# Exponentials as the stationary operand of the value product, three shared score banks, and FFN loads and token steps spread over the weight chunks

## The diff under test

- The value product has the exponentials as the stationary operand: four matmuls of 128x128 weights (one for each 128 queries) with 65 moving columns (64 values and one of ones), in place of one with 512 columns. The output has queries on the partitions and takes one bank (`OV`) for all groups; a group waits until the one before it is normalised.
- A group is normalised by one VectorE reciprocal of 128x4 and one multiply of 128x256; ScalarE's logarithm and exponential of 64x512 each are gone.
- The scores have three banks (`RB`). A bank is lent to a projection of queries and keys, and in the second attention's end to a transpose, and is then given back; `E` has eight buffers. ScalarE alone empties the projections made in the loop.
- The causal attention's end has no transposes. The other attention's has them ahead of its output projection: 8 matmuls of 128 columns and two evictions by ScalarE for each of 16 token blocks.
- In the FFNs the loads of tokens and residuals and the stores go out one at a time between weight chunks, and the normalising, maximum, scale and rounding of a token block go to four successive chunks.

The diff, cut to its core:

```diff
+PROJECT_AT = ((4, 4), (5, 3), (6, 3), (7, 3), (8, 3))
+
+
+def loop_plan(causal):
+
+
+    nb = len(b_tiles(causal))
+    nt = NPAIR * nb
+    begin, free = {}, {}
+    mm, ev = p_due(causal)
+    for c in range(2, NPAIR):
+        for k in range(8):
+            its = [i for i in range(nb) for (k2, _, _) in mm[i] if k2 == k]
+            out = [i for i in range(nb) for (k2, _) in ev[i] if k2 == k]
+            begin[(c - 2) * nb + its[0]] = ("P", c, k)
+            free[(c - 2) * nb + out[-1] + 2] = ("P", c, k)
+    if not causal:
+        for i, due in enumerate(end_due(False)):
+            for tt in due:
+                for h in range(2):
+                    begin[(NPAIR - 1) * nb + i + 2 * h] = ("T", tt, h)
+                    free[(NPAIR - 1) * nb + i + 2 * h + 2] = ("T", tt, h)
+    bank = {("S", u): u for u in range(3)}
+    scores, nxt = [[] for _ in range(nt)], 3
+    for t in range(nt):
+        if t in begin:
+            bank[begin[t]] = bank["S", t]
+        elif nxt < nt:
+            bank["S", nxt] = bank["S", t]
+            scores[t].append((nxt, ("S", t)))
+            nxt += 1
+        if t in free and nxt < nt:
+            bank["S", nxt] = bank[free[t]]
+            scores[t].append((nxt, free[t]))
+            nxt += 1
+    return bank, scores, {v: k for k, v in begin.items()}
+
+
+def value_due(causal):
+
+
+    tiles, ends = b_tiles(causal), last_tiles(causal)
+    kts = [kt for c in range(NPAIR) for (_, _, kt) in (tiles if c + 1 < NPAIR else ends)]
+    out, norm, v, soonest = [[] for _ in kts], {}, 0, 0
+    for t in range(len(kts)):
+        while v <= t and len(out[t]) < 2:
+            if kts[v] == 0:
+                if t < max(v + 2, soonest):
+                    break
+            out[t].append(v)
+            v += 1
+            if v < len(kts) and kts[v] == 0:
+                norm[t + 1] = v
+                soonest = t + 3
+    out[-1] += range(v, len(kts))
+    return out, norm
 
 
...
         for k in range(8):
-            for ic in range(NIC):
-                mm[16 * k + 6 + ic].append((k, ic, 1))
+            for i in range(4):
+                mm[16 * k + 5 + i].append((k, 2 * i, 2))
             for h in range(2):
-                ev[16 * k + 14 + h].append((k, h))
+                ev[16 * k + 11 + h].append((k, h))
...
-    E = [sb("E%d" % i, [128, 512], BF16) for i in range(4)]
-    lnd = sb("lnd", [128, 512], F32)
-    rec = [sb("rec%d" % i, [128, 512], F32) for i in range(2)]
+    E = [sb("E%d" % i, [128, 512], BF16) for i in range(NE)]
...
-    SB = (PA[:, 0:512], PA[:, 512:1024])
+    RB = (PA[:, 0:512], PA[:, 512:1024], PA[:, 1024:1536])
+    OV = PA[:, 1536:1808].rearrange("p (j d) -> p j d", j=4)
     OB = (PA[:, 1024:1536], PA[:, 1536:2048])
...
-        first, by = {"stat": (1, 1), "quant": (8, 5), "turn": (11, 5)}[step]
+        first, by = {"stat": (3, 1), "norm": (8, 5), "peak": (9, 5), "scale": (10, 5), "quant": (11, 5),
+                     "turn": (13, 5)}[step]
...
+
+                        pe.wait_ge(S["aread"], n.now("slot"))
+                        taken(f, 14)
+                    elif before[0] == "S":
+                        pe.wait_ge(S["exp"], exp0 + before[1] + 1)
+                    elif before[0] == "P":
+                        taken(f, 8 * before[1] + before[2])
+                    else:
+                        pe.wait_ge(S["otEv"], 2 * before[1] + before[2] + 1)
                     q, k = QK[c % 3][hl], QK[c % 3][2 + hl]
                     edge = causal and kt >= 4 * qb
                     rows = 65 if hl == 0 else 128
-                    mm = pe.matmul(SB[t % 2][:, c0:512], k[0:rows, kt * 128:(kt + 1) * 128],
+                    to = RB[bank_of["S", t]]
+                    mm = pe.matmul(to[:, c0:512], k[0:rows, kt * 128:(kt + 1) * 128],
                                    q[0:rows, qb * 512 + c0:qb * 512 + 512],
                                    start=True, stop=not edge, skip_group_check=True)
                     if edge:
-                        mm = pe.matmul(SB[t % 2][:, c0:c0 + 128], ident[:, :], diagk[:, :],
+                        mm = pe.matmul(to[:, c0:c0 + 128], ident[:, :], diagk[:, :],
                                        start=False, stop=True, skip_group_check=True)
                     mm.then_inc(S["sB"], 1)
 
-                def value(t, group):
+                def value(t):
                     c, i = divmod(t, nb)
                     hl, qb, kt = (tiles if c + 1 < NPAIR else ends)[i]
-                    c0 = first_col(qb, kt)
                     pe.wait_ge(S["exp"], exp0 + t + 1)
                     if kt == 0:
-                        if group >= 2:
-                            pe.wait_ge(S["norm"], norm0 + group - 1)
-                        taken(n.now("burst") - 1)
-                        if group < 2:
-                            taken(n.now("burst") - 2)
+                        g = n.now("group")
+                        n.up("group")
+                        if g:
+                            pe.wait_ge(S["norm"], norm0 + g)
+                        else:
+                            taken(f, 15)
+                    j0 = first_col(qb, kt) // 128
                     last = kt == (4 * qb + 3 if causal else NTT - 1)
-                    pe.matmul(OB[group % 2][:, c0:512], Vc[:, kt, c, 64 * hl:64 * hl + 128],
-                              E[t % 4][:, c0:512], start=(kt == 0), stop=last,
-                              skip_group_check=True).then_inc(S["pv"], 1)
+                    for j in range(j0, 4):
+                        mm = pe.matmul(OV[:, j, 0:65], E[t % NE][:, j * 128:(j + 1) * 128],
+                                       V4[:, kt, 2 * c + hl, 0:65], start=(kt == 0 and j == 0),
+                                       stop=last, skip_group_check=True)
+                    mm.then_inc(S["pv"], 1)
+
+                def turn_heads(tt, h):
+
+                    if tt % 4 == 0 and h == 0:
+                        pe.wait_ge(S["norm"], norm0 + 8 * NPAIR - 6 + tt // 2)
+                    if tt < 12:
+                        t = began["T", tt, h]
+                        pe.wait_ge(S["exp"], exp0 + t + 1)
+                        to = RB[bank_of["T", tt, h]]
+                    else:
+                        if 2 * tt + h >= 27:
+                            pe.wait_ge(S["otEv"], 2 * tt + h - 2)
+                        to = RB[(2 * tt + h) % 3]
+                    for m in range(4):
+                        at = 512 * h + 128 * m
+                        mm = pe.matmul(to[:, m * 128:(m + 1) * 128], O3[:, tt, at:at + 128], ident[:, :],
+                                       start=True, stop=True, skip_group_check=True)
+                    mm.then_inc(S["otTr"], 1)
...
+                n["group"] = 0
+                for u in range(3):
+                    score(u, None)
                 for t in range(nt):
                     c, i = divmod(t, nb)
-                    if (tiles if c + 1 < NPAIR else ends)[i][2] == 0:
-                        group += 1
-                    if t + 2 < nt:
-                        score(t + 2)
-                    value(t, group)
+                    for (u, before) in scores[t]:
+                        score(u, before)
+                    for u in vdue[t]:
+                        value(u)
                     if c + 1 == NPAIR:
-                        for (tt, m0, m1) in edue[i]:
-                            join(tt, m0, m1)
+                        for h in range(2):
+                            for tt in edue[i - 2 * h] if not causal and i >= 2 * h else ():
+                                turn_heads(tt, h)
+                        m = 0
+                        for r, k in PROJECT_AT:
+                            for tt in edue[i - r] if not causal and i >= r else ():
+                                project(tt, m, m + k)
+                            m += k
...
-                def logarithm(g, pv):
-
-                    hl = (g // 4) % 2 if g // 8 + 1 < NPAIR else g % 2
-                    act.wait_ge(S["pv"], pv0 + pv)
-                    if g:
-                        act.wait_ge(S["rec"], rec0 + g)
-                    if g >= 2:
-                        act.wait_ge(S["norm"], norm0 + g - 1)
-                    lo, hi = 64 * hl, 64 * (1 - hl)
-                    act.activation(lnd[lo:lo + 64, :], OB[g % 2][hi:hi + 64, :], AF.Ln).then_inc(S["lnd"], 1)
-
-                def inverse(g):
-                    hl = (g // 4) % 2 if g // 8 + 1 < NPAIR else g % 2
-                    lo = 64 * hl
-                    act.wait_ge(S["lnd"], n.up("lnd"))
-                    act.activation(rec[g % 2][lo:lo + 64, :], lnd[lo:lo + 64, :], AF.Exp,
-                                   scale=-1.0).then_inc(S["rec"], 1)
-
-                for k in range(16):
-                    n["bank%d" % k] = k % 2 if k >= 8 else k // 4
+                                       bank[64 * h:64 * h + 64, :], AF.Copy).then_inc(S["qkA"], 1)
+
```

(143 more changed lines are left out.)

198 lines of the change are left out of this document (102 added, 96 removed).

## What the kernel has to compute

```python
x = L0_attn_a_x                                   # (8, 2048, 1024) float32
x = x + attn_a(layernorm(x), gamma, beta, w_qkv)  # causal, 16 heads of 64
x = x + ffn(layernorm(x), w_gate, w_up, w_down)
x = x + attn_b(layernorm(x), w_qkv, w_proj, b_proj)  # not causal, with a projection
x = x + ffn(layernorm(x), w_gate, w_up, w_down)
# attn: softmax(q k^T / 8) v, head by head
# ffn:  silu(bit(x, w_gate)) * bit(x, w_up), then bit(., w_down); inner size 4096
# bit(x, w): x rounded to 8 bits by each token's largest value, w to {-1, 0, 1} times its mean magnitude
```

## Where the time went without the edit

| | us |
|---|---|
| median of 3 runs | 3678.4 |
| lowest, highest | 3674.22, 3686.1 |
| the profiled execution (slowest core) | 3758.6 |
| its cores | 3651.4 to 3758.6 |
| TensorE busy in it | 3243.2 (86%) |
| VectorE | 2270.0 (60%) |
| ScalarE | 1863.1 (50%) |
| GpSimd | 448.3 (12%) |

### Profiler output for the unedited kernel

How to read it: one execution, slowest core, us unless ns; L and a number is a source line. 1 busy time by engine, 2 the same in 40 slices (tenths; PEclk the granted TensorE clock), 3 DMA queues, 4 the chain that set the end, 5 groups by cost and what they waited for, 6 DMA issues and landing times.

```text
span 3758.6 us, 53851 instructions; the slowest of 8 cores (3651.4 to 3758.6 us)
## 1 busy us (share of the span) xinstructions
PE 3243.2 (86%) x14240; PEld 1285.2 (34%) x14240; DVE 2270.0 (60%) x3064; ACT 1863.1 (50%) x3262; POOL 448.3 (12%) x413
## 2 busy tenths in 40 slices
PE   4888788886899999986878888888978999999998
PEld 2322233323344444433322222222233334344443
DVE  4575667774568564633787777777833657464441
ACT  3678655566335343322237777777863334242320
POOL 0211588890000000000000000000000000000000
PEclk9988998887899999997989999999999878888887
DMA  6554455564444445554000000000123334443534
GB/s 186 191 157 146 132 174 170 168 179 151 163 147 167 164 165 174 172 183 148 6 6 7 1 7 7 7 1 1 24 82 144 133 129 141 157 146 124 174 125 155
DMA packets 121786, 442.82 MB, mean 118 GB/s; under 512 B 15264, under 2 KB 15520, under 8 KB 121120
## 3 DMA queue, kind: packets, MB, share of 16 engines
q1 hardware_dynamic: 81808, 292.57, 23.0%
q0 software_dynamic: 39696, 146.82, 13.3%
HBM read 395.16 MB, written 58.72 MB: 121 GB/s over the span
## 4 chain that ended last, share of the span: by engine, by line
PE 62%; DVE 12%; issue 10%; ACT 8%; DMA 6%; POOL 1%; SPq 1%; DVEq 0%; ACTq 0%; POOLq 0%
PE PA L694 9%; PE PB L694 9%; PE PA L520 8%; PE PA L540 7%; PE PA L735 7%; PE PA L467 6%; PE PB L735 6%; PE PB L492 5%; DVE mx L1185 3%; ACT E L941 3%; PE PB L460 2%; PE PB L577 2%; ACT sil L990 1%; DMA win<-wg 1%; DMA betaT<-beta 1%
## 5 line engine op out<-in xcount | busy, mean ns | idle before, releaser
L941 ACT ACTIVATE E<-PA 128x512 bf16<-128x512 f32 (+3 forms) x1664 | 911.6, 570 | 415.1 <-PE PA L520 296.6
L1185 DVE TENSOR_REDUCE mx<-PB 128x2 f32<-128x1024 f32 (+3 forms) x780 | 884.4, 1156 | 258.2 <-PE PB L492 198.0
L540 PE MATMUL PA<-E,Vp 128*128 128x512 bf16 (+3 forms) x1664 | 652.4, 393 | 52.8 <-DVE QB L1160 21.2
L694 PE MATMUL PB<-xT,WGU 128*128 128x512 bf16 x2048 | 501.8, 412 | 24.0 <-DVE tgb L1397 14.4
L520 PE MATMUL PA<-QA,KA 65*128 65x512 bf16 (+1 forms) x832 | 337.3, 407 | 72.6 <-ACT E L941 65.8
L520 PE MATMUL PA<-QB,KB 128*128 128x512 bf16 (+1 forms) x832 | 314.3, 378 | 81.0 <-ACT E L941 77.4
L467 PE MATMUL PA<-actT,WQK 128*128 128x512 bf16 x1024 | 344.5, 404 | 36.7 <-DVE QB L1160 10.8
L492 PE MATMUL PB<-KA,QA 64*128 64x512 bf16 (+3 forms) x780 | 305.7, 392 | 24.9 <-DVE mx L1185 23.4
L694 PEld LDWEIGHTS PB<-xT,WGU 128*128 128x128 bf16 x2048 | 211.8, 104 | 311.5 <-issue 191.6
L994 ACT ACTIVATE hab<-H 128x512 f32<-128x512 f32 x256 | 161.3, 630 | 309.0 <-DVE H L1408 309.0
L492 PE MATMUL PB<-KB,QB 64*128 64x512 bf16 (+3 forms) x780 | 306.7, 393 | 0.0
(11 more groups left out here) (165 smaller groups left out, 3613.3 us busy)
## 6 DMA issues: line engine op xcount, KB each, us to landing
WGU<-wgu_t SPq DMA_DIRECT2D x254, 512.0 KB, 3.5
WD<-wd_t SPq DMA_DIRECT2D x128, 512.0 KB, 3.7
win<-wg POOLq DMA_DIRECT2D x64, 512.0 KB, 4.9
win<-wu POOLq DMA_DIRECT2D x64, 512.0 KB, 4.5
win<-wd POOLq DMA_DIRECT2D x64, 512.0 KB, 4.7
X<-x SPq DMA_DIRECT2D x8, 2048.0 KB, 11.8
wgu_t<-wtr POOLq DMA_DIRECT2D x64, 256.0 KB, 2.6
wd_t<-wtr POOLq DMA_DIRECT2D x32, 256.0 KB, 3.4
```

Source lines behind the costliest of these rows:

```text
L540: pe.matmul(OB[group % 2][:, c0:512], Vc[:, kt, c, 64 * hl:64 * hl + 128], E[t % 4][:, c0:512], start=(kt == 0), stop=last, skip_group_che ...
L694: mm = pe.matmul(GU[G % 2][:, b * 512:(b + 1) * 512], w[:, u * D + ic * 128:u * D + (ic + 1) * 128], xT_of(G)[:, ic * 512:(ic + 1) * 512], ...
L941: act.activation(E[t % 4][:, c0:512], SB[t % 2][:, c0:512], AF.Exp, scale=0.125).then_inc(S["exp"], 1)
L1185: dve.tensor_reduce(mx4[:, qt, :, ch], ps[:, :, 0:w], AXX, ALU.max).then_inc(S["aread"], 1)
```

## On the chip

The kernel now needs 5.7% less time.

The changed kernel took 3466.4 us (median; 3458.7 to 3486.5), against 3678.4 us (3674.2 to 3686.1) for the kernel before on the same chip: a ratio of 0.9427, 95% interval 0.9395 to 0.9460, so by the ratio about 211 us less. The forecast was 3550 us, between 3450 and 3660.

A forecast was written before the change was run, and what follows sets the result against it. No engine was taken as full in the second attention: exponentials and scores wait in turn, leaving VectorE at about 0.69 us a tile. Gains of 113 + 35 + 5 - 25 = 128 us gave 3550 us, range 3450 to 3660.

The forecast's parts named there:

- the second attention 60 where 113 were: Second attention: 1024 tiles, each 0.11 us shorter, were forecast to save 113 us.
- the causal attention 60 where 35 were: Causal attention: 640 tiles at half the second attention's gain a tile were forecast to save 35 us.
- 25 us were taken off as an allowance: Whole sum: 25 us less gain, for denser matmuls at a lower clock and for the single value bank.
- the FFNs keep TensorE busy for 298.18 of 300 us, so spreading loads and steps buys 5 us at most: FFNs: TensorE was taken as full at a clock of 0.83, leaving at most 5 us to gain.
- The third bank and eight buffers take away most of that wait: Second attention: exponential and scores wait in turn with two banks; ScalarE idled 187.4 us, most of which should go.
- the forecast's 0.80 to 0.84 us: Second attention: the new time of one tile, down from 0.93 us.
- The 0.68 us for ScalarE: Second attention: ScalarE's work a tile after losing 2 x 33 us of logarithms and inverses and gaining some 30 us of evictions.
- The ends add nothing to the sum: Attention ends: the causal one loses 128 transposes, the other gains as many, so nothing in the sum.
- The value product costs 0.17 us, 0.04 less: Attentions: four pairs of 65 columns cost 0.11 to 0.24 us, by estimate 0.17, against 0.21 for 512 columns.
- The rival story: Attentions: exponentials' weight loads don't hide, value product 0.40 us, groups held for normalising: 3750 us; chance of slower 0.11.

## Looking back

### Why the forecast had the direction right and the size too small

**The outcome.** The kernel went from about 3678 to 3466 us, some 211 us less (ratio 0.9427), where 128 us were forecast. It has two causes of about the same size. The new order of loads and token steps in the FFNs is worth about 101 us: with it alone undone the ratio was 0.9703, and put alone on the kernel before it took 95 us off. The new attentions are worth the other 109 us, and in them the largest piece is the head start that the third score bank gives: with the scores held back to two ahead, and all else new, the kernel took 3532 us, 70 us more.

**The sum, term by term.** On core 0 the FFNs gained 91 us where 5 were forecast, the second attention 60 where 113 were, the causal attention 60 where 35 were, and 25 us were taken off as an allowance. The errors of 86, -52, 25 and 25 us cancel in part: that the time still fell between 3450 and 3660 us, as forecast, is partly luck.

**The step that failed: "the FFNs keep TensorE busy for 298.18 of 300 us, so spreading loads and steps buys 5 us at most".** It was read from one window, 3300 to 3600 us on core 7. That window opens just behind the stall: on that core VectorE had waited 11.4 us for the last block's tokens, their last statistics ran at 3295 us, and TensorE had waited 8.4 us for VectorE's scaled gate in the 30 us ahead of the window; inside it that wait is 1.3 us. The waits over the whole trace told otherwise: on core 0, 62.1 us in which the gate and up matmuls waited for the scaled gate, and some 25 us for weights. The chain was a late load. The statistics of the next tokens stood at chunk 1 of a block and their load was queued behind chunk 5's weights; VectorE stood still for 50.0 us in 6 waits of up to 10 us, with the scaled gate behind it in its queue, and TensorE with it. Moving only that load ahead took off 26 to 29 us. Putting the four steps of a token block back into one chunk cost the new kernel about 32 us; no trace shows the waits behind these. Putting loads and stores back into groups of four, tokens early, brought 35.3 us of waits for weights where about 4 were, and 3514.5 us in its single execution, 48 us more; that size has no interval.

**A gap can cost more than its length.** In the kernel before, an idle stretch of 5.01 us of TensorE in the first FFN was followed by a window of 5 us at a granted clock of 0.50 (1.2 GHz) and one of 0.86, before it was 1.00 (2.4 GHz) again. That fits with 91 us saved in the FFNs of core 0 for some 75 us of TensorE's waits removed there (102 us of waits for gates, weights and freed banks before, 27 after), but no run separates the two.

**"The third bank and eight buffers take away most of that wait", at 0.11 us a tile in the second attention.** The bank's worth is shown, 70 us over both attentions; what the eight buffers add is not. But ScalarE's wait did not go: it stood idle before the exponentials for 225.8 of 800 us, where 188.9 were before on the same core. The tile fell from 0.907 to 0.849 us, by 0.058 us and not 0.11, so the second attention was 60.5 us shorter and not 113. The new tile is near the forecast's 0.80 to 0.84 us; it was the old one, 0.93 us, that was read too long, since its window from 1900 us opens 17.6 us ahead of the loop's first exponential, and without them it gives 0.914 us. The 0.68 us for ScalarE was also summed too high: busy 578.5 us for 856 tiles in that window, less 66 for logarithms and inverses and more 30 for evictions, is 0.63 us, and 0.61 us was measured after. The rows taken for the value product's 0.21 us were those of a score matmul, which has the same 512 columns.

**"The ends add nothing to the sum".** The causal attention was 60.4 us shorter, not 35. From the starts of the exponentials on core 0, its first seven pairs of heads took 34 us less, what was forecast for the whole, and its last pair, between whose tiles the transposes had stood, 67.6 us in place of 93.9, 26 us less. The second attention's last pair, which has the transposes still, took 6 us less. No run isolates the transposes.

**"The value product costs 0.17 us, 0.04 less".** It costs 0.13 us, 0.08 less: four loads of 128x128 weights hide entirely, and a pair of load and 65 columns takes 0.033 us. The Trainium skill's page "TensorE: Matmul & The Clock Gate", section "Back-to-back issue gap", gives about 81 ns a matmul of 128 columns in a stream of load and matmul pairs; an estimate from it for four such pairs is 0.32 us, more than one matmul of 512 columns takes here. The trace does not agree: with 128 value columns put back, successive matmuls with their own weights start 0.055 us apart (median on core 0), and the measurement decides. The same section's isolated gap of N/2.4 + 2.5 ns, by an estimate 30 ns for 65 columns and 56 ns for 128, does agree with the 33 ns and the 55 ns.

**But the columns were worth almost nothing in time.** With 128 columns in each value matmul in place of 65, so 512 a tile again, the kernel took 3478 us, only 12 more, which the intervals do not tell from none, although 63 columns x 6272 matmuls / 2.4 GHz are 165 us of TensorE. In the second attention's loop the granted clock was 0.98 with the wide matmuls and 0.91 with the narrow ones, both on core 0, and in the causal attention 0.91 and 0.84. TensorE had room between its waits, and at least part of what streaming was saved came back as a lower clock. Whether the saved columns would show at a steady clock wasn't run. The forecast's 25 us off "for denser matmuls at a lower clock" had a lower clock right, but it came with fewer columns streamed.

**ScalarE.** Its logarithm and inverse for each group are 150 us of busy time; put back, without the wait on the value product that they had, they cost 33 us. The forecast had counted them only as room.

**The rival story**, that the loads of the exponentials would not hide and the single value bank would hold each group, did not happen: PE waited 42.5 us in all on core 0 for the value bank to be normalised, and the loads were hidden.

### What to carry to other kernels

A window that shows an engine full speaks for that window alone: where a loop prepares the next block, read the waits of the whole stage, and look at what stands in the in-order queue ahead of the operation that the main engine waits for. A load queued behind five weight chunks for a step at chunk 1 stopped three engines. When you divide a window by the work in it, let it open at the first piece of that work. Taking columns off an engine that waits for others between its bursts was worth 12 of 165 us here; another buffer that lets it run ahead was worth 70.

### What the hardware showed beyond what was expected

- Pairs of a 128x128 bf16 weight load and a 65-column matmul ran 0.033 us apart at full clock, in bursts of four, though the record of one such load is 0.10 us long; with 128 columns they ran 0.055 us apart.
- Less streaming in the attention loop went with a lower granted clock: 0.97 before (128x512), 0.98 with the new order and 128 columns, 0.91 with 65 columns, 0.90 with 65 columns and two scores ahead. Windows of core 0 of the kernel before and of the kernel with scores two ahead:

```profile
1880.00:2680.00 800.00, 701.61 (x3011) 225.11 (x3009) 614.95 (x608) 570.48 (x998) 3.19 (x6) 0.97 0.04 7
```

```profile
1820.00:2620.00 800.00, 694.83 (x5684) 355.47 (x5762) 598.81 (x633) 553.99 (x981) 3.19 (x6) 0.90 0.04 7
```
